# Cross attention and a mixture of experts: projections in the even slots, values of four key tiles in the odd slots, six buffers of probabilities

## What was changed

Of a unit's four slots the even ones (0 and 2) now hold all projections and the odd ones (1 and 3) weigh the values of four key tiles. The buffers of probabilities grow from four to six, and four small arrays of the gate move onto the space of the rotary factors. The order on ScalarE and VectorE, the turns of the two projection banks and the waits follow. The low and high halves of the values' weights are made in the last slot of the unit before the one that needs them, and for the first such group ahead of the loop. The sum over the probabilities of the unit before moves from slot 0 to slot 1.

```diff
-        P_SLOTS = 4
+        P_SLOTS = 6
...
         def q_bank(w):
-            return piece_bank(pieces_before(w) + (0 if w == 0 else 1))
+            return piece_bank(pieces_before(w) + (0 if w == 0 else 2))
         def k_bank(w, half):
-            order = (1, 2) if w == 0 else (0, 2)
+            order = (1, 2) if w == 0 else (1, 3)
...
-            return piece_bank(pieces_before(2 * group - 1 + p // 2) + 3 + p % 2)
+            return piece_bank(pieces_before(2 * group - 1 + p // 2) + (0, 4)[p % 2])
...
# ScalarE, in the loop
                     if jj == 0 and u > 0:
                         copy_o(u - 1)
+                    if jj == 1 and w < UNITS:
+                        high_q(w)
+                    if jj == 2 and u > 0:
+                        copy_den(u - 1)
+                    if jj == 3 and group < GROUPS:
+                        copy_v(group, 2 * (u % 2) + 1)
                     if c < ST * UNITS:
                         exp_scores(c)
...
                         exp_scores(c + 1)
-                    if jj == 0 and w < UNITS:
-                        high_q(w)
+                    if jj == 0 and group < GROUPS:
+                        copy_v(group, 2 * (u % 2))
                     if jj == 1 and w < UNITS:
                         high_k(w, 0)
+                    if jj == 2 and u % 2 == 0 and group < GROUPS:
+                        high_qk_weights(group)
+                    if jj == 3 and u % 2 and group + 1 < GROUPS:
+                        high_v_weights(group + 1)
                     if jj == 3 and w < UNITS:
                         high_k(w, 1)
-                    if jj >= 2 and group < GROUPS:
-                        copy_v(group, 2 * (u % 2) + jj - 2)
...
# VectorE, in the loop
+                    if jj == 1 and w < UNITS:
+                        low_q(w)
                     if jj == 2 and w < UNITS:
                         low_k(w, 0)
                     if c < ST * UNITS:
                         clip_and_sum(c)
...
                         clip_and_sum(c + 1)
-                    if w < UNITS:
-                        if jj == 0:
-                            rope_terms(w, 0)
-                            low_q(w)
-                        if jj == 1:
-                            rope_terms(w, 1)
-                        if jj == 3:
-                            low_k(w, 1)
+                    if jj == 0 and w < UNITS:
+                        rope_terms(w, 0)
+                    if jj == 0 and u >= 2:
+                        norm_heads(u - 2)
+                    if jj == 2 and w < UNITS:
+                        rope_terms(w, 1)
+                    if jj == 2 and u % 2 == 0 and group < GROUPS:
+                        low_qk_weights(group)
                     if jj == 2 and u >= 1:
                         invert_sums(u - 1)
-                    if jj == 0 and u >= 2:
-                        norm_heads(u - 2)
+                    if jj == 3 and u % 2 and group + 1 < GROUPS:
+                        low_v_weights(group + 1)
+                    if jj == 3 and w < UNITS:
+                        low_k(w, 1)
...
# TensorE: project_q
-                    pe.wait_ge(v_copied, V_PIECES + 2 * (w - 1))
+                    pe.wait_ge(v_copied, min(V_PIECES + 2 * (w - 1) + 1, V_PIECES * GROUPS))
...
# TensorE, in the loop
                         score(c + 2)
                         score(c + 3)
-                    if w < UNITS:
-                        if jj == 0:
-                            project_k(w, 0)
-                            project_q(w)
-                        if jj == 1:
-                            project_k(w, 1)
-                    else:
+                    if jj == 0 and group < GROUPS:
+                        project_v(group, 2 * (u % 2))
+                    if jj == 0 and w < UNITS:
+                        project_k(w, 0)
+                        project_q(w)
+                    if jj == 2 and w < UNITS:
+                        project_k(w, 1)
+                    if jj == 2 and group < GROUPS:
+                        project_v(group, 2 * (u % 2) + 1)
+                    if jj % 2 == 0 and w == UNITS:
                         wo_whole(jj)
-                    if jj >= 2 and group < GROUPS:
-                        project_v(group, 2 * (u % 2) + jj - 2)
-                    weigh_values(c)
-                    weigh_values(c + 1)
-                    if jj == 0 and u > 0:
+                        wo_whole(jj + 1)
+                    if jj % 2:
+                        for n in range(c - 2, c + 2):
+                            weigh_values(n)
+                    if jj == 1 and u > 0:
                         sum_probs(u - 1)
```

More of the change, by code:

```diff
@@ L82, in xattn_moe_kernel @@
         v_sb = sb("v_sb", [PART, 2, ST, GW])
-        P_SLOTS = 4
+        P_SLOTS = 6
         probs = sb("probs", [PART, P_SLOTS, 2, N])
         psum_acc = sb("psum_acc", [PART, 2, 2 * N])
+        cos_space = here()
         cosT = sb("cosT", [PART, S])
@@ L123, in xattn_moe_kernel @@
         lmax = sb("lmax", [PART, NT])
-        shifted = sb("shifted", [PART, NT, E])
-        expd = sb("expd", [PART, NT, E])
         esum = sb("esum", [PART, NT])
         gate = sb("gate", [PART, NT])
-        first = sb("first", [PART, NT, E])
         fmax = sb("fmax", [PART, NT])
@@ L131, in xattn_moe_kernel @@
         mask_b = sb("mask_b", [PART, NT, E], BF16)
-        weight = sb("weight", [PART, NT, E])
         ctx_n = attn_T[:, 0:4, :].rearrange("p a (t d) -> p (a t) d", d=DIM)
@@ L142, in xattn_moe_kernel @@
         WT_l = over("WT_l", [PART, KT, E, DIM], ctx_space + w_bytes, FP32R)
+        shifted, expd, first, weight = [over(name, [PART, NT, E], cos_space + n * 4 * NT * E)
+                                        for n, name in enumerate(("shifted", "expd", "first", "weight"))]
         W_nat = over("W_nat", [PART, E * KT, DIM], x_space)
@@ L492, in _ @@
                 scale_turned(1, g)
+            high_v_weights(1)
             exp_scores(0)
@@ L501, in _ @@
                         copy_o(u - 1)
+                    if jj == 1 and w < UNITS:
[4 more added lines that the diff above has]
+                        copy_v(group, 2 * (u % 2) + 1)
                     if c < ST * UNITS:
                         exp_scores(c)
-                    if jj == 1 and u > 0:
-                        copy_den(u - 1)
-                    if u % 2 == 0 and group < GROUPS:
-                        if jj == 0:
[L508 to L511, removed]
                         exp_scores(c + 1)
-                    if jj == 0 and w < UNITS:
-                        high_q(w)
+                    if jj == 0 and group < GROUPS:
+                        copy_v(group, 2 * (u % 2))
                     if jj == 1 and w < UNITS:
                         high_k(w, 0)
+                    if jj == 2 and u % 2 == 0 and group < GROUPS:
+                        high_qk_weights(group)
+                    if jj == 3 and u % 2 and group + 1 < GROUPS:
+                        high_v_weights(group + 1)
                     if jj == 3 and w < UNITS:
                         high_k(w, 1)
-                    if jj >= 2 and group < GROUPS:
-                        copy_v(group, 2 * (u % 2) + jj - 2)
             copy_o(LAST)
@@ L713, in _ @@
             dve.wait_ge(turned_low_last, LAST_TURNS)
+            low_v_weights(1)
             clip_and_sum(0)
@@ L724, in _ @@
                         clip_and_sum(c)
-                    if u % 2 == 0 and group < GROUPS:
-                        if jj == 0:
[L727 to L730, removed]
-                        clip_and_sum(c + 1)
-                    if w < UNITS:
-                        if jj == 0:
-                            rope_terms(w, 0)
-                            low_q(w)
-                        if jj == 1:
-                            rope_terms(w, 1)
-                        if jj == 3:
-                            low_k(w, 1)
+                        clip_and_sum(c + 1)
+                    if jj == 0 and w < UNITS:
[6 more added lines that the diff above has]
+                        low_qk_weights(group)
                     if jj == 2 and u >= 1:
                         invert_sums(u - 1)
-                    if jj == 0 and u >= 2:
-                        norm_heads(u - 2)
+                    if jj == 3 and u % 2 and group + 1 < GROUPS:
+                        low_v_weights(group + 1)
+                    if jj == 3 and w < UNITS:
+                        low_k(w, 1)
             norm_heads(LAST - 1)
@@ L908, in project_q @@
                 if w > 0:
-                    pe.wait_ge(v_copied, V_PIECES + 2 * (w - 1))
+                    pe.wait_ge(v_copied, min(V_PIECES + 2 * (w - 1) + 1, V_PIECES * GROUPS))
+                if w == LAST:
+                    pe.wait_ge(k_terms, 2 * HALVES * w)
                 cols = slice(b_ * N, (b_ + 1) * N)
@@ L923, in project_k @@
                 elif half == 0:
```

(26 more changed lines are left out.)

## The computation

```python
q = (lat @ Wq).reshape(b, n, HEADS, DHEAD).transpose(0, 2, 1, 3)
kv = ctx @ Wkv
k, v = jnp.split(kv, 2, axis=-1)
...
k = apply_rope(k, cos[None, None], sin[None, None])
attn = jnp.einsum('bhnd,bhsd->bhns', q, k) * DHEAD ** (-0.5)
attn = jnp.clip(attn, -11.0, 11.0)
attn = jax.nn.softmax(attn, axis=-1)
out = jnp.einsum('bhns,bhsd->bhnd', attn, v)
...
x = x + out @ Wo + bo
x = x + ffn(_layernorm(x), wg, W, b)
```

## Baseline

| | |
|---|---|
| Median of three runs | 500.27 us (500.17 to 500.52) |
| Profiled execution, its own time | 500.61 us |
| Span of the profiled execution | 498.6 us |
| Granted TensorE clock, mean | 0.988 |
| PE busy | 461.5 us (93%) |
| DVE busy | 413.4 us (83%) |
| ACT busy | 234.1 us (47%) |
| POOL busy | 151.8 us (30%) |
| PE's share of the chain that ended last | 86% |

### One profiled run, no edit

One profiled execution on the slowest core, in us unless ns is written; L12 is line 12 of the kernel. 1 busy time (PEld: TensorE's weight loads), 2 busy tenths in 40 slices (PEclk: granted clock), 3 DMA queues, 4 the chain that ended last, 5 costly groups with the idle time before them and its releaser, 6 DMA issues.

```text
span 498.6 us, 7077 instructions
## 1 busy us (share of the span) xinstructions
PE 461.5 (93%) x2540; PEld 287.5 (58%) x2540; DVE 413.4 (83%) x678; ACT 234.1 (47%) x320; POOL 151.8 (30%) x174
## 2 busy tenths in 40 slices
PE   0267879999999999999999999999999999999997
PEld 0256545555555655455555656455555556988875
DVE  5999988878898897988898798979897765678876
ACT  1555726456454745555564646456454441612000
POOL 4658940506233232505142232406132200000000
PEclk9999789999999999999999999999999999999999
DMA  8904023314331332334134224214132900000011
GB/s 191 259 26 43 1 28 79 33 33 44 95 47 26 55 79 42 33 95 44 27 40 107 42 23 104 31 35 45 30 42 37 274 23 22 23 0 1 2 42 42
DMA packets 36273, 28.00 MB, mean 56 GB/s; under 512 B 16744, under 2 KB 30064, under 8 KB 36240
## 3 DMA queue, kind: packets, MB, share of 16 engines
q0 software_dynamic: 6320, 8.53, 16.4%
q1 hardware_dynamic: 29920, 19.03, 13.0%
HBM read 17.98 MB, written 1.11 MB: 38 GB/s over the span
## 4 chain that ended last, share of the span: by engine, by line
PE 86%; DVE 10%; DMA 1%; issue 1%; ACT 0%; SPq 0%; DVEq 0%
PE psum L983 24%; PE psum L970 19%; PE psum L931 10%; PE psum L954 9%; PE psum L1110 9%; PE psum L914 4%; PE psum L1019 3%; PE psum L992 3%; PE psum L1026 2%; DVE probs L588 2%; DVE bn L578 2%; DMA attn_T<-in_ctx_dram 1%; DVE var L585 1%; DVE probs L684 1%; PE psum L1134 1%
## 5 line engine op out<-in xcount | busy, mean ns | idle before, releaser
L350 POOL DMA_DIRECT2D k_rot<-k_sin x128 | 115.9, 1421 | 227.5 <-DVE k_rot L653 227.5
L467 ACT ACTIVATE probs<-psum 128x1024 f32<-128x1024 f32 x128 | 127.9, 1027 | 78.2 <-PE psum L970 77.8
L983 PE MATMUL psum<-probs,v_sb 128*64 128x512 f32 x512 | 124.4, 606 | 0.1
L684 DVE TENSOR_SCALAR probs<-probs 128x1024 f32<-128x1024 f32 x128 | 89.0, 701 | 42.0 <-ACT probs L467 41.9
L692 DVE TENSOR_TENSOR psum_acc<-psum_acc,probs 128x1024 f32<-128x1024 f32 x96 | 118.1, 1230 | 3.3
L983 PEld LDWEIGHTS psum<-probs,v_sb 128*64 128x64 f32 x512 | 31.2, 136 | 53.6 <-issue 39.1
L970 PE MATMUL psum<-q_hi,k_hi 64*128 64x512 f32 x256 | 58.2, 451 | 0.3 <-ACT probs L467 0.3
L970 PEld LDWEIGHTS psum<-q_hi,k_hi 64*128 64x128 f32 x256 | 24.3, 186 | 54.7 <-issue 49.0
L970 PE MATMUL psum<-q_lo,k_hi 64*128 64x512 f32 x256 | 51.2, 395 | 0.0
L970 PE MATMUL psum<-q_hi,k_lo 64*128 64x512 f32 x256 | 50.9, 392 | 0.0
L448 ACT CAST k_hi<-k_rot 128x512 fp32r<-128x512 f32 x32 | 19.8, 620 | 46.7 <-DMA k_rot<-k_sin 46.7
(11 more groups left out here) (139 smaller groups left out, 701.8 us busy)
## 6 DMA issues: line engine op xcount, KB each, us to landing
k_rot<-k_sin POOLq DMA_DIRECT2D x128, 64.0 KB, 3.3
rden_b<-rden_scratch SPq DMA_DIRECT2D x32, 128.0 KB, 2.8
attn_T<-in_ctx_dram SPq DMA_DIRECT2D x4, 512.0 KB, 6.9
wqk_raw<-in_L_xattn_Wq_dram SPq DMA_DIRECT2D x8, 256.0 KB, 3.3
wqk_raw<-in_L_xattn_Wkv_dram SPq DMA_DIRECT2D x8, 256.0 KB, 3.6
wv_raw<-in_L_xattn_Wkv_dram SPq DMA_DIRECT2D x8, 256.0 KB, 3.7
W_nat<-in_L_ffn_W_dram SPq DMA_DIRECT2D x1, 2048.0 KB, 12.5
x_sb<-in_x_dram SPq DMA_DIRECT2D x2, 512.0 KB, 4.7
```

The costliest lines, as they stand in the source:

```text
L350: pool.dma_start(k_rot[to, half, :], k_sin[of, half, :], accum_op=ALU.add).then_inc(k_swapped[half], 16)
L467: nc.scalar.activation(probs[:, c % P_SLOTS, :, :], scores[c % 2], ACT.Exp, scale=SCALE).then_inc(exp_done, 1)
L684: nc.vector.tensor_scalar(chunk(c), chunk(c), E_MIN, E_MAX, ALU.max, ALU.min).then_inc(clipped, 1)
L983: last = nc.tensor.matmul(o_ps[head_rows(h), :], v_sb[:, u // 2 % 2, j, at + h * DHEAD:at + (h + 1) * DHEAD], probs[:, c % P_SLOTS, h, :], ...
```

## Measured

New time over old: 1.0957, so slower.

| | before | after |
|---|---|---|
| Median (lowest to highest), 4 runs each | 500.22 us (499.63 to 500.52) | 548.4 us (546.16 to 549.17) |
| Ratio, 95% interval | | 1.0957 (1.0923 to 1.0992) |
| Span of the profiled execution | 498.6 us | 545.9 us |
| First to last start of a score matmul | 52.7 to 409.3 us | 54.3 to 457.0 us |

The kernel became 9.6% slower. The loop of the 16 units, from the first score matmul to the last, took 402.7 us instead of 356.6 us: 46.1 of the 47.3 us of span. The stages ahead of it and behind it kept their lengths to within 2 us. A unit lasts 25.6 us on average instead of 22.5.

The account below looks back on a forecast made before the run. The prediction took TensorE as the bound: 62 fewer crossings at 0.18 us save 11.2 us, with 0.2 us allowed for the weight split moved ahead of the loop, giving 489.3 us, range 486.5 to 494.

Parts of the forecast that it names:

- That TensorE bounds the loop, so that a microsecond off its stream is one off the end: Between 70 and 435 us TensorE's largest group idles 0.1 us in all, so time saved there shortens the kernel equally.
- The gain from fewer changes of matmul form: On TensorE, a unit's crossings between matmul forms fall from twelve to eight; 62 fewer at 0.18 us save 11.2 us.
- That the copy ahead of the query's projection comes just in time: ScalarE's copy of the values piece, behind two exponentials of 1.03 us that begin during the scores, was expected just in time.
- The list of what is added: Added waits: query's copy, VectorE's reordered work, output weights one slot later, six buffers; only 0.2 us allowed, for the weight split.
- The way to the other side: Strongest contrary case: copy 1 us late in each of 15 units, VectorE's weights late in seven; about 504 us; slower 0.06.
- VectorE's late weights, the output weights and the six buffers: One sum less (1.23 us) leaves VectorE room; output weights load about 7 us before use; six buffers keep exponentials from waiting.

## Review

### Why the prediction was wrong

The main cause of the measured outcome: ScalarE runs in order, and the change left it standing, twice in a unit, ahead of a cast of the keys whose DMA (it adds the swapped sine terms of the rotation) had started only one slot before. Two rounds of exponential, clip and sum, rotation product, DMA and cast then closed a ring of about 12.8 us each, and 25.6 us per unit became the pace of the loop, where TensorE had needed 22.5 us; over 15 units that is some 46 us, and the loop took 46.1 us longer. With both casts and VectorE's low halves behind them placed later and everything else as in the change, the kernel took 492.1 us instead of 548.4 us, and ScalarE's idle time ahead of the casts went from 157.6 to 7.1 us. With the DMA left out altogether (and half of the rotation with it), it took 482.5 us.

- **That TensorE bounds the loop, so that a microsecond off its stream is one off the end.** Right of the kernel before (0.1 us of idle time ahead of its largest group in 365 us), and taken to hold after the change too, where it was wrong: TensorE's share of the chain fell from 86% to 25%.
- **The gain from fewer changes of matmul form, 62 crossings of 0.18 us, 11.2 us.** The mechanism held, and its size nearly. Where TensorE was the limit again, with both casts later, a unit took 21.85 us instead of 22.47 us: 0.62 us over four crossings, 0.16 us each. In the change as it was made this gain bought nothing, since TensorE no longer set the pace. The Trainium skill, TensorEngine Tiling (Array Packing), section Key Properties, states that a change of tiling mode drains TensorE; the trace agrees in that time is lost there, with a start about 0.10 us late at the change and another 0.10 us at the second matmul.
- **That the copy ahead of the query's projection comes just in time, since its two exponentials begin during the scores.** It didn't, and here the loss showed on TensorE, but this isn't its cause. The exponentials didn't begin during the scores: in one unit the scores were made by 264.7 us, but ScalarE stood for 5.30 us, until 266.65 us, ahead of the cast of the second half of the keys, and began the first exponential only at 267.65 us. The query waited 38.7 us over 13 units.
- **The list of what is added, and what it left out.** This is the step that failed. It named the copy, the weights, the output weights and the buffers, and put ScalarE's wait for the rotation DMA at nothing, as the diff doesn't touch that DMA. But the diff moved the second half's projection and products from slot 1 to slot 2 and left its cast at slot 3. Before, the cast came two slots behind the products, and the DMA of 5 to 6 us was over when ScalarE came; after, it came one slot behind, and ScalarE's idle time ahead of the casts rose from 46.7 us in 16 waits to 157.6 us in 30. The page of before had the warning: ScalarE already waited 46.7 us for the DMA of the one half that had a single slot, without cost while TensorE had the scores in hand.
- **The way to the other side, 504 us by a late copy of 1 us in 15 units and late weights.** The right place for the symptom, with a third of its size and not its cause. Moving that copy ahead of the exponentials gave 550.95 us, no better than 548.4 us: the query waited 12.5 us less and the scores 13.1 us more.
- **VectorE's late weights, the output weights and the six buffers.** None of them set the time: in the changed kernel TensorE waited 0.2 us in all for the values' weights and not at all for the output weights, and no exponential waited for a buffer. With only the second half's cast moved later, TensorE did wait 7.0 us for the values' weights.

The Trainium skill, PSUM — Partial Sum Buffer, section Engine vs sequencer instructions, states that ScalarE's and VectorE's queues are strictly first in, first out; the trace agrees: nothing on ScalarE passed the cast that waited until 266.65 us, though the scores for the two exponentials behind it had been made 1.9 us before. And the rule in DMA: Bandwidth & Descriptors of the Trainium skill, section Rules for kernel authors, to issue a DMA early and wait on its semaphore late is borne out by the fall from 548.4 to 492.1 us with the waits moved later.

What stays open: with only the second half's cast and low half moved later the kernel took 507.2 us, and how its last 15 us part between ScalarE's remaining wait and VectorE's low halves was not measured separately; both are in its chain, and neither set the pace any more when the first half's cast and low half were moved too. And when the second half's projection and products alone were moved in the old kernel (566.6 us), TensorE also waited 38.4 us for the products. The chain there, from 249 to 304 us, doesn't touch TensorE, but why the loss was larger than in the whole change isn't shown.

### What to carry to other kernels

When work moves by a slot, follow each asynchronous step behind it (a DMA above all) to the instruction that waits for it, and count the slots between: an engine that works in order and has 58% idle time can still set the pace if it stands ahead of a wait while others need what is queued behind. Write down the time of a whole round from one such wait to the next, and compare it with the pace of the engine that is the limit; here twice 12.8 us against 22.5 us. The wait that the profile shows on the busiest engine may be the end of such a round: if moving its immediate cause only hands the idle time to the next wait, look for the ring.

### What the runs showed of the hardware that was not expected

A pause of TensorE can cost more than its length. In the changed kernel, behind an idle stretch of 3.2 us that ended at 295.4 us, the granted clock fell: from 295.4 to 299 us its mean was 0.58, and matmuls of 512 columns started 0.43 us apart instead of 0.23 us, which is the step from the 2.4 to the 1.2 GHz level for most of that stretch. Behind an idle stretch of 2.48 us that ended at 270.2 us it stayed at 1.00. The length alone doesn't tell them apart: behind one of 2.50 us that ended at 168.2 us the mean from 170.3 to 172.6 us was 0.50. TensorE's busy time was 466.4 us in the changed kernel and 453.2 us with both casts later, for the same 2,540 matmuls, although both make the same crossings: some 13 us, for the most part slower matmuls, which is an estimate from the mean granted clock of 0.959 against 0.979. Since TensorE wasn't in the ring, these came on top of its busy time and not, one for one, on top of the total.

The rows after the pause, TensorE of the changed kernel:

```profile
295.45 0.47 PE L917 MATMUL psum<-xT_h,wqk_h 128*128 128x512 f32 x1 [3.20 <-ACT v_sb L435]
295.76 0.45 PE L917 MATMUL psum<-xT_l,wqk_h 128*128 128x512 f32 x1
296.00 0.63 PE L917 MATMUL psum<-xT_h,wqk_l 128*128 128x512 f32 x1
296.43 0.63 PE L917 MATMUL psum<-xT_h,wqk_h 128*128 128x512 f32 x1
```
